# The second mixture layer of a four-block network: its output products and their gates formed in another way, in other slots

**Profiler page.** One profiled execution on the slowest core, in us unless ns is written; L12 is line 12 of the kernel. 1 busy time (PEld: TensorE's weight loads), 2 busy tenths in 40 slices (PEclk: granted clock), 3 DMA queues, 4 the chain that ended last, 5 costly groups with the idle time before them and its releaser, 6 DMA issues. The chain is left out here.

```text
span 502.6 us, 7291 instructions
## 1 busy us (share of the span) xinstructions
PE 419.5 (83%) x2282; PEld 311.4 (62%) x2282; DVE 335.4 (67%) x924; ACT 272.7 (54%) x635; POOL 261.1 (52%) x299
## 2 busy tenths in 40 slices
PE   3668998899899979967898667697888899788797
PEld 3556886678688635556677334254564698456696
DVE  4787464767985287988766657766745501799943
ACT  1675756566576558634666635255551486244441
POOL 1445988877688569538777557634310000244510
PEclk9897999899999989999999856789995999799889
DMA  8600000000000170000000000300300000000001
GB/s 357 252 1 0 2 1 2 0 0 2 0 2 0 40 297 0 2 1 0 1 1 1 1 1 1 115 0 2 132 37 1 1 1 1 1 0 1 1 1 42
DMA packets 2198, 16.36 MB, mean 33 GB/s; under 512 B 368, under 2 KB 1008, under 8 KB 1264
## 3 DMA queue, kind: packets, MB, share of 16 engines
q1 hardware_dynamic: 2160, 15.90, 8.2%
HBM read 15.38 MB, written 0.52 MB: 32 GB/s over the span
## 5 line engine op out<-in xcount | busy, mean ns | idle before, releaser
L422 POOL TENSOR_TENSOR ln_rstd<-ln_var_eps,half_neg 128x2 f32<-128x2 f32 x32 | 22.6, 705 | 114.2 <-DVE ln_var_eps L1664 114.1
L1889 DVE TENSOR_TENSOR scores<-region,banks 128x512 f32<-128x512 f32 x64 | 43.7, 684 | 41.0 <-ACT region L1487 18.3
L1487 ACT ACTIVATE region<-banks 128x512 f32<-128x512 f32 x68 | 40.6, 599 | 35.4 <-PE banks L811 32.3
L1402 ACT ACTIVATE scores<-scores 128x512 f32<-128x512 f32 x48 | 30.3, 631 | 53.8 <-DVE scores L1958 31.6
L518 POOL TENSOR_TENSOR rounded_scores<-scores,rounded_probsT 128x512 fp32r<-128x512 f32 x32 | 42.6, 1331 | 9.6 <-ACT rounded_probsT L1494 9.5
L907 PEld LDWEIGHTS banks<-in_first,scores 128*128 128x128 f32 x192 | 24.8, 149 | 32.0 <-issue 15.2
L1692 DVE SCALAR_TENSOR_TENSOR in_first<-banks,tanh_gain,in_first 128x256 f32<-128x256 f32 x28 | 13.3, 475 | 38.0 <-PE banks L1149 29.4
L907 PE MATMUL banks<-in_first,scores 128*128 128x128 f32 x192 | 31.3, 288 | 7.4 <-ACT scores L1402 4.2
L446 POOL TENSOR_TENSOR scores<-scores 128x192 f32<-128x192 f32 x48 | 28.7, 598 | 10.3 <-ACT scores L1542 5.6
L1494 ACT CAST rounded_probsT<-scores 128x512 fp32r<-128x512 f32 x48 | 29.5, 615 | 8.2 <-DVE scores L1889 8.1
L2073 DVE SCALAR_TENSOR_TENSOR scores<-banks,gates,scores 128x192 f32<-128x192 f32 x64 | 26.6, 417 | 9.5 <-PE banks L985 7.9
(11 more groups left out here) (309 smaller groups left out, 1255.6 us busy)
## 6 DMA issues: line engine op xcount, KB each, us to landing
in_moe0a<-p_moe0a SPq DMA_DIRECT2D x1, 2176.0 KB, 12.0
in_moe0b<-p_moe0b SPq DMA_DIRECT2D x1, 2176.0 KB, 16.7
w_high<-p_mixw SPq DMA_DIRECT2D x1, 2048.0 KB, 7.6
in_moe0b<-p_moe2b SPq DMA_DIRECT2D x1, 2048.0 KB, 8.6
in_moe0a<-p_moe2a SPq DMA_DIRECT2D x1, 2048.0 KB, 7.7
w_high<-p_gqa SPq DMA_DIRECT2D x1, 1408.0 KB, 6.0
in_first<-p_first SPq DMA_DIRECT2D x1, 1228.0 KB, 5.3
in_attn<-p_attn SPq DMA_DIRECT2D x1, 993.0 KB, 7.3
```

What stands on the lines that cost most here:

```text
L1402: A(S[:, i % 6, :], S[:, i % 6, :], ACT.Exp, scale=1.0 if s == 4 else SCALE[s])\
L1487: A(H1[:, i % 2, :], PS[:, 6 + i % 2, :], ACT.Gelu_apprx_tanh).then_inc(sig["h1"], 1)
L1889: tt(Hg[:, i % 2, :], H1[:, i % 2, :], PS[:, 4 + i % 2, :], ALU.mult).then_inc(sig["hg"], 1)
```

**Old kernel.**

| what | before |
|---|---|
| time of the kernel, median of three | 504.55 us |
| profiled execution: its own time / its span | 504.43 us / 502.6 us |
| mean granted TensorE clock over the span | 0.922 |
| TensorE busy | 419.5 us (83%) |
| VectorE busy | 335.4 us (67%) |
| ScalarE busy | 272.7 us (54%) |
| GpSimd busy | 261.1 us (52%) |

**Task.**

```python
logits = normalize(flat, -1) @ normalize(sim_matrix, 0) - sigmoid(gates)      # 1024 x 16
g = softmax(where(mask > 0, relu(logits), -inf))                             # the gates
q, k, v = (sum_e g[..., e] * (h @ W_e) for W in (q_proj, k_proj, v_proj))     # 1024 x 64 each
a = softmax(causal(q @ k.T * 64 ** -0.5)) @ v                                 # per batch, 256 x 64
out = sum_e g[..., e] * (a @ o_proj[e])                                       # o_proj[e]: 64 x 128
x = x + tanh(g_ffn) * out
```

**Modification.** The output projections are mixed in another place: the gates multiply the attended values in front of the product and no longer its results behind it. The gates of four tiles are transposed, with their high and low halves stacked on partitions 0 to 15 and 32 to 47; a product with a 0/1 matrix (`spread3`) repeats them over 64 partitions for each expert; VectorE multiplies that with the attended values, which lie twice, one above the other (v is stored doubled); and four fp32 products of 128 x 128 per group of four experts add all experts up in PSUM, where the residual reads them. There are 16 groups (four per batch); those of the first batches stand between the q, k, v slots, and 18 steps follow the slots. The slots are no longer shared by parity: ScalarE gets 39 and VectorE 25 (`OWN3`). Banks, semaphores and the steps of residual, layer norm and queries of layer 4 move along with this.

```diff
-        SLOTS3, ROUNDS3 = NT * PAIRS3, 2 * NT
-        ZBANK3, QKBANK3, SBANK3, TBANK3, ABANK3 = 2, 0, 1, 6, 7
+        SLOTS3, TAIL3 = NT * PAIRS3, 18
+        ZBANK3, QKBANK3, ABANK3, BPBANK3, OBANK3 = 2, 0, 1, [6, 5], 7
...
+        OWN3 = ["AADAAADA", "AADAAADA", "ADAADADA", "ADADADAD", "ADAADADA", "ADADADAD", "ADAADADA", "ADADADAD"]
...
+        GT3, GTOUT3 = [21, 48], [22, 49]
...
-        LAST3 = {"qkT": (12, 17), "qk": (18,), "scores": (18, 18), "masked": (19, 19), "exp": (20, 20),
-                 "normal": (21, 21), "scaled": (21, 21), "PT": (22, 22), "PTout": (22, 23), "attend": (23, 23), "hi": (24,), "lo": (25,)}
...
+        LAST3 = {"qkT": (12, 20), "qk": (21,), "scores": (22, 22), "masked": (22, 23), "exp": (23, 24),
+                 "normal": (25, 25), "scaled": (25, 25), "PT": (25, 26), "PTout": (26, 27), "attend": (27, 27), "aT": (28,)}
...
+        BP3 = [37, 40, 43, 46, 53, 56, 59, 62, 67, 68, 70, 71, 76, 77, 78, 79]
+        MIX3 = [38, 41, 44, 47, 54, 57, 60, 63, 68, 69, 72, 74, 77, 78, 79, 80]
+        OUT3 = [41, 44, 47, 50, 57, 60, 63, 66, 69, 70, 71, 74, 78, 79, 80, 81]
...
-        RES4, RSQRT4, LN4, LNT4, LNO4, Q4, QO4 = [4, 8, 12], [2, 4], [7, 11], [9, 13], [10, 14], [11, 15], [12, 15]
+        RES4, RSQRT4, LN4, LNT4, LNO4, Q4, QO4 = [52, 67], [6, 7], [62, 74], [66, 74], [67, 75], [69, 77], [70, 78]
...
             def outputs3(r):                                   # TensorE
-                t, half = divmod(r, 2)
-                pe.wait_ge(sig["a3_lo"], t // 2 + 1)
-                if r >= 2:
-                    pe.wait_ge(sig["y_dve"], 4 * (r - 1))
-                    pe.wait_ge(sig["y_act"], 4 * (r - 1))
...
-                for i, (a, o) in enumerate(((aThi, O3hi), (aThi, O3lo), (aTlo, O3hi))):
-                    m0 = mm(bank(k), a[lo, t // 2, q], o[lo, c], start=(i == 0), stop=(i == 2))
-                    m1 = mm(bank(k + 1), a[up, t // 2, q], o[up, c], start=(i == 0), stop=(i == 2))
...
+            def spread_gates3(v):
+                b, k = divmod(v, E1 // 4)
...
+                for q in range(2):
+                    p = 2 * k + q
+                    m = mm(bank(bpbank3(v))[:, q * T:(q + 1) * T], spread3[0:E0, p * P:(p + 1) * P],
+                           gT3[0:E0, b * T:(b + 1) * T], start=True, stop=True)
+                m.then_inc(sig["bp_mm"], 1)
+            def outputs3(v):
+                b, k = divmod(v, E1 // 4)
+                pe.wait_ge(sig["mix_set"], v + 1)
...
+                for q in range(2):
+                    p = 2 * k + q
+                    for j in range(2):
+                        m = mm(obank3(b)[:, j * C:(j + 1) * C], mixT[:, v % 4, q * T + j * P:q * T + (j + 1) * P],
+                               w("o3")[:, p * C:(p + 1) * C], start=(p == 0 and j == 0), stop=(p == PAIRS3 - 1),
+                               skip_group_check=True)
+                m.then_inc(sig["mix_used"], 1)
...
-            def outputs3(r):                                   # ScalarE
-                    A(Y3[:, n % RING3, :], PS[:, ZBANK3 + r % 2 * 2 + 1, q * C:(q + 1) * C], ACT.Identity,
-                      scale=G16[:, t, 2 * k + 1:2 * k + 2]).then_inc(sig["y_act"], 1)
...
-            def outs3(t):                                      # GpSimd
-                    tt(outP3, a, Y3[:, n % RING3, :], ALU.add).then_inc(sig["y_sum"], 1)
...
-            def outputs3(r):                                   # VectorE
-                    stt(o, PS[:, ZBANK3 + r % 2 * 2, q * C:(q + 1) * C], G16[:, t, 2 * k:2 * k + 1],
-                        Y3[:, n % RING3, :] if k == 0 else o, ALU.mult, ALU.add).then_inc(sig["y_dve"], 1)
+            def gates_out3(p):
+                dve.wait_ge(sig["g3T_mm"], p + 1)
+                g = gT3[0:E0, p * HALF:(p + 1) * HALF]
+                link(cp(g, PS[0:E0, BPBANK3[0], :]))
+                tt(g[32:64, :], PS[32:64, BPBANK3[0], :], g[32:64, :].bitcast(F32), ALU.subtract)\
+                    .then_inc(sig["g3T_set"], 1)
...
+            def mix3(v):
+                b, k = divmod(v, E1 // 4)
+                dve.wait_ge(sig["bp_mm"], v + 1)
...
+                tt(heads(mixT[:, v % 4, :], T), heads(PS[:, bpbank3(v), :], T),
+                   aT3[:, b % 2, :].unsqueeze(1).broadcast_to([P, 2, T]), ALU.mult).then_inc(sig["mix_set"], 1)
```

More of the change, by code:

```diff
@@ L352, in turn_bank @@
                 return 3
+            if s == 4 and b < 2:
+                return 2 + b
             return {0: 6, 0.5: 4, 1: 6}.get(s, 0) + b % 2
@@ L363, in part3, with owned3, scaled3, added3 @@
         def part3(k):
-            n = E1 * 4 * D1
+            n = E1 * 3 * D1
             return slice(k * n // len(W3), (k + 1) * n // len(W3))
+        def owned3(who, n):
+            return sum(OWN3[m // PAIRS3][m % PAIRS3] == who for m in range(n))
+        def scaled3(t):
+            return 2 * owned3("A", t * PAIRS3)
+        def added3(t):
+            return 2 * owned3("D", t * PAIRS3)
+        def summed3(t):
+            return scaled3(t) - 2 * t
+        def bpbank3(v):
+            return BPBANK3[v % 2 if v >= 8 else 0]
+        def obank3(b):
+            return PS[:, OBANK3 if b < B - 1 else ABANK3, 0:2 * C]
+        def qbank(s, b):
+            return 2 + b if s == 4 and b < 2 else b % 2
         def bank7(n):
@@ L436, in sums3 @@
             def sums3(t):
-                for k in range(2, PAIRS3):
-                    n = t * PAIRS3 + k
+                first, sums = scaled3(t), summed3(t)
+                for k in range(2, scaled3(t + 1) - first):
+                    n = first + k
                     pool.wait_ge(sig["z_act"], n + 1)
                     if k > 2:
-                        pool.wait_ge(sig["z_sum"], t * (PAIRS3 - 2) + k - 2)
+                        pool.wait_ge(sig["z_sum"], sums + k - 2)
                     elif t:
@@ L455, in sums3 @@
                     .then_inc(sig["v3_set"], 1)
-            def outs3(t):
[L459 to L467, removed]
-                    tt(outP3, a, Y3[:, n % RING3, :], ALU.add).then_inc(sig["y_sum"], 1)
[L469 to L473, removed]
             def cast_ints():
@@ L897, in unit_scores @@
                     pe.wait_ge(sig["PT_set"], v - n + 1)
+                if s == 4 and u == 3:
+                    pe.wait_ge(sig["resid"], 4 * B - 1)
                 lh = hT[:, t * P:(t + 1) * P] if s == 6 else qT[:, t * P:(t + 1) * P]
@@ L939, in attention @@
                         pe.wait_ge(sig["PT_set"], UBASE[s] + u + 1)
-                        if u == 0:
-                            pe.wait_ge(sig["acc_evac"], 2) if s == 2 else pe.wait_ge(sig["resid"], 4 * B)
+                        if u == 0 and s == 2:
+                            pe.wait_ge(sig["acc_evac"], 2)
                         if q == 0 and t >= 2:
@@ L984, in gated3 @@
                 mm(o, hThi3[:, a], W3lo[:, c], start=False, stop=False)
[L985 removed]
+                mm(o, hTlo3[:, a], W3hi[:, c], start=False, stop=True).then_inc(sig["z_dve_mm" if OWN3[t][k] == "D" else "z_act_mm"], 1)
             def queries_keys_transpose3(t):
+                b, j = divmod(t, 2)
                 pe.wait_ge(sig["qk_sum"], t + 1)
[L990 to L992 removed]
+                if b and j == 0:
+                    pe.wait_ge(sig["s3_sub"], 2 * b)
+                tr(bank(QKBANK3)[:, j * P:(j + 1) * P], qk3[:, j, :], ident).then_inc(sig["qkT_mm"], 1)
             def scores3(t):
@@ L1007, in probs_transpose3 @@
                     pe.wait_ge(sig["PT3_set"], t)
+                if t % 2 == 0 and t:
+                    pe.wait_ge(sig["a3_set"], t // 2)
                 for k in range(t % 2 + 1):
-                    m = tr(bank(TBANK3)[:, k * P:(k + 1) * P], S3[:, t % 4, k * P:(k + 1) * P], ident)
+                    m = tr(bank(ABANK3)[:, k * P:(k + 1) * P], S3[:, t % 4, k * P:(k + 1) * P], ident)
                 m.then_inc(sig["PT3_mm"], 1)
@@ L1026, in attend3, with gates_transpose3 @@
                 m.then_inc(sig["a3_mm"], 1)
-            def outputs3(r):
-                t, half = divmod(r, 2)
-                pe.wait_ge(sig["a3_lo"], t // 2 + 1)
-                if r >= 2:
-                    pe.wait_ge(sig["y_dve"], 4 * (r - 1))
-                    pe.wait_ge(sig["y_act"], 4 * (r - 1))
-                else:
[L1036 to L1040, removed]
-                for i, (a, o) in enumerate(((aThi, O3hi), (aThi, O3lo), (aTlo, O3hi))):
-                    m0 = mm(bank(k), a[lo, t // 2, q], o[lo, c], start=(i == 0), stop=(i == 2))
-                    m1 = mm(bank(k + 1), a[up, t // 2, q], o[up, c], start=(i == 0), stop=(i == 2))
-                m0.then_inc(sig["y_even"], 1)
-                m1.then_inc(sig["y_odd"], 1)
+            def gates_transpose3(p):
+                pe.wait_ge(sig["g3_set"], p + 1)
+                if p:
+                    pe.wait_ge(sig["g3T_set"], 1)
+                    pe.wait_ge(sig["mix_set"], E1 // 4)
+                for t in range(4 * p, 4 * p + 4):
```

(171 more changed lines are left out.)

92 lines of the change are left out of this document (40 added, 52 removed).

**Estimate beforehand.** The prediction took about 43 us of the span to hang on the old tail, where no engine was full. Less a new 17 us chain and 5 us for longer slots, that saved 21 us: 484 us, range 475 to 494.

**After the run.** The kernel now needs 2.5% less time.

The kernel after takes 492.92 us (median of four, 491.8 to 493.78), the kernel before 504.85 us in the same comparison: ratio 0.9749, 95% interval 0.972 to 0.9779. It is faster by about 12 us, where 484 us had been forecast.

A forecast was written before the change was run, and what follows sets the result against it.

The forecast's parts named there:

- Its reading of the old tail: Output rounds from 275.5 to 316.6 us, then layer 4's scores: about 43 us, no engine full, products and gated blocks alternating.
- a chain of 17 us that nothing hides: Behind the last slot: last batch's attention some 10 us, four multiplications and products 5 us, hand-overs 2 us.
- I expect the slots to end about 5 us later: Slots before the tail: added TensorE work ends them about 5 us later, since VectorE is relieved in the early ones.
- the slots' term: In the forecast sum, the 5 us by which the slots were expected to end later.
- ScalarE's 14 scalings: Among the slots: 14 more gate scalings at 417 ns (5.8 us) go to ScalarE, which has room.
- My 8 to 9 us: Among the slots: half of the 64 fp32 products, at 288 ns at most, give TensorE some 8 to 9 us more.
- later stages keep their order and only move forward: Stages after the changed tail: same order, moved forward; the forecast sum has no term for them.
- The stated way to the other side: Slots: products wait for VectorE's multiplications, passes lose full clock, slots grow over 30 us: 512 us; slower by over 1%: 0.03.

**Why the prediction came out too low.**

The main cause of the gain is the tail behind the slots: from the last slot to the next layer's scores it took 44.9 us before and takes 20.7 us after. The prediction gave 43 and 17. Its reading of the old tail was borne out: no engine is full, products and gated blocks go to and fro. In the kernel before, with two of three product passes taken out, the tail fell only to 41.0 us; with half of the gated blocks taken out it fell to 36.1 us; with both, to 32.6 us, where the sum of the two gains gives 32.2. In these traces, one execution of each, the parts stood in series. The change does away with the series: experts add up in PSUM, VectorE makes 16 multiplications of 684 ns in place of 64 gated blocks of 351 ns, and GpSimd has 5 instructions left in the tail where it had 61. The higher clock has a share too: the granted clock of the tail rose from 0.70 to 1.00, and the 29 pairs of old products that ran at half clock took 0.43 us each, where one at full clock took 0.23 us. That is at most 5.8 us, an estimate that leaves TensorE's other work there out; no run separates this share.

The new tail was forecast as a chain of 17 us that nothing hides: the last batch's sums, softmax and attended values, then four multiplications and their products. It measured 20.7 us. The sum had 5 us for the last batch's four multiplications and their products. It had nothing for the output products of the earlier batches that were still to be made: ten of the 16 groups lie behind the last slot, and those of the earlier batches carry the chain for 5.0 us, between the steps of the last batch's attention. With half of all output products left out the tail fell by 2.2 us, so they do stand on that chain.

The step that failed is "I expect the slots to end about 5 us later, since in the early slots VectorE, not TensorE, is the one relieved". The slots grew from 55.5 to 69.9 us, by 14.4 us. In the trace the kernel gained 11.3 us where 21 had been forecast; of the 9.7 us between them the slots are 9.4, the smaller tail gain 1.8 and a later start 2.2, and layer 4 and the rest gave 3.7 back. The later start isn't the change's: it is there before any changed product runs, and variants of one and the same kernel differ by about 2 us in it. The range, 475 to 494 us, held the time of 492.9 us by 1.1 us, with the slots' term at about a third of its size; that it held owes something to its width. The slots' part has two halves:

- The first 30 steps grew by 5.0 us where I had expected them to get shorter. Slots given from VectorE to ScalarE bring GpSimd two more additions each, and I had costed only ScalarE's 14 scalings. In a tile with six of eight slots on ScalarE, GpSimd makes ten additions, one every 0.74 us (0.60 us of work and 0.14 us between them), and ScalarE waited 8.5 us for its ring of buffers. With the slots shared evenly again the first part fell by 2.9 us, GpSimd's busy time in it from 23.67 to 18.28 us, and the kernel took 488.9 us. The other 2.1 us of this part's growth stay open. So the uneven sharing costs about 4 us; with even slots the kernel is faster than the one after.
- The later steps grew by 9.4 us. There TensorE is busy 33.65 of 34.70 us, and what is put among the slots isn't hidden, but added. My 8 to 9 us were half of the output products at 288 ns each; fewer lie there and they cost less (six groups of 0.89 us, 5.3 us). I left out the spreading products (eight pairs of 0.43 us, 3.4 us) and the slower pass behind six of these pairs (0.38 us for 0.18 us, 1.2 us in all). That makes 9.9 us, of which TensorE's old idle time took in little: 2.3 us of idle time became 1.1. With half of the output products left out this stretch fell by 2.4 us for 2.7 us of work.

That later stages keep their order and only move forward was right but for 3 us: the stretch from layer 4's scores to the next experts fell from 78.5 to 75.5 us. In its first ten microseconds the granted clock was 0.67 before and 1.00 after. No run isolates this, and part of it may be chance: variants of the kernel before took 76.3 to 80.8 us there.

The stated way to the other side, slots longer by over 30 us at half clock, did not come about: the granted clock was 0.87 in the first part and 1.00 in the second.

The Trainium skill bears on GpSimd's additions. "GPSIMD Engine Reference", section 3.1, puts an addition of two SBUF inputs at about 2.6 cycles per element, against about one on VectorE. This trace agrees: an addition took 597 ns for 192 columns and 461 ns for 128, which is 2.1 ns for each further column, and 2.6 cycles at that section's 1.2 GHz are 2.2 ns (an estimate from the page's figures). The rest, about 0.19 us by these two durations, doesn't depend on the columns.

**What to carry to other kernels.**

When work moves from one engine to another, follow what each piece triggers on a third: here a slot moved to ScalarE brought GpSimd 1.2 us more, and GpSimd became the limit. A gap is worth filling only where the engine has one: read its busy time in the very stretch (TensorE 23 of 30 us in the first part of the slots before, 23 of 25 us in the second), count how many of the new instructions really fall into it, and price each, the small helpers too. Where a stage is slow though no engine is full, leave out one side, then the other, then both; if the gains in that stage add up the parts stand in series, and a form with fewer hand-overs is worth trying. Look at the clock of each run beside its time.

**What the runs showed of the hardware that was not expected.**

- Where work was taken from TensorE its granted clock fell too. The kernel before with a third of the products in its tail ran that tail at a granted clock of 0.56 in place of 0.70; with gated blocks taken out and the products kept it was 0.74. The kernel after with even slots and half of its output products had 0.53 between 290 and 300 us, and its tail took 20.4 us at 0.75; with uneven slots the same tail took 18.5 us at 0.91. One execution of the kernel with even slots and half of the products had a mean clock of 0.954 and took 480.9 us, the other three 0.933 and 487.5 to 488.8 us.
- In the old tail two products of 64 rows ran side by side (their starts lie 0.04 us apart or less), so that a pair advanced by 0.43 us at half clock, and by 0.23 us at full clock. "TensorE: Matmul & The Clock Gate", Part 1, of the Trainium skill gives 426.7 ns from start to start for 512 columns at 1.2 GHz; the trace agrees.
- An fp32 product of 128x128 by 128 columns stands as two instructions of 0.11 us each on the chain at full clock, while the rows give 275 ns for one: busy times of pipelined matmuls overlap, and a sum must be made from steps of the chain.
- The first pass of 128 rows behind a product of 64 rows took 0.38 us on the chain in place of 0.18 us, eight times of eight in the later slots (six behind spreading products, two behind score products).
